# Attention scores of two sequences on four row groups, head sums in their own bank, eps on ScalarE, and new orders on four engines

## Chip, core and metric

One core of a Trainium2 chip. The metric is the device time of one execution in microseconds (us), here as the median of three runs, and for the profile as one execution that the hardware profiler recorded.

## What is computed

32 sequences of 128 tokens, width 128, all float32, through one decoder layer: `x = layernorm(x + mamba(x))`, then `x = layernorm(x + cross_attention(x, ctx))`, then `x = layernorm(x + experts(x))`. In the mamba block the convolution's result is replaced by ones, so its output is `(y * silu(x @ Wz)) @ W_out`, with one `y` of 256 channels by 128 positions for all sequences. The attention has 8 heads of 16, and its softmax goes over the heads, not the keys:

```
scores = einsum('bhqd,bhkd->bhqk', q, k) / sqrt(16)
attn = softmax(scores, axis=1)
```

The expert block sends each token to the best of 8 experts (128 to 512 to 128, exact gelu) and scales the result by its gate.

## The kernel before

The program is written out by hand, engine by engine, with semaphores. The sequences go through in 8 units of 4 (UB); each engine has a function `unit(a)` that lists its steps in order, and steps of neighbouring units overlap (a + 2 is at the mamba product, a at the attention, a - 2 at the routing). Nothing plans the order: what stands earlier in a list goes earlier, and every step waits on semaphores for its inputs and for its buffers to be free.

A prologue computes `y`, the gates `silu(x @ Wz)` (`gates`) and the keys (`keys`). Then, per unit: TensorE `mix` (product with W_out into bank W0), VectorE `ln1`, GpSimd `ln1_power` (eps, power -0.5, shift), ScalarE `normed_x1`, TensorE `turn_x1` (transposition), `queries` (L398), ScalarE `head_queries` (L680: four copies of the queries, each masked to every fourth head). For each of the four sequences j of a unit: TensorE `score` (L422, two products on 64 rows each, into the two banks 0 and 1 or 2 and 3), VectorE `maximum` (L909) over heads and `shift` (L917, into tile E), ScalarE `exps` (L648), TensorE `head_sum` (L431, eight products with the identity, into the first columns of the same banks), VectorE `inverse` (L927), GpSimd `normalize` (L1228), TensorE `context` (L444, on four column tiles). Then `copy_context`, `project` (L456), `ln2`, `ln2_power`, `normed_x2`, `turn_x2` (L469), `route_logits` (L479), and the routing: `best_logit`, `ranks`, `best_rank`, `onehots`, `positions`, `own_positions`, `count`, `gate_score`, `places`, and `scatter`, which writes the tokens by indirect DMA from GpSimd's queue to one list per expert in DRAM.

Of the eight PSUM banks, 0 to 3 hold scores and head sums, W0 (4) the mix, x2 turned, and positions, W1 (5) x1 turned and values, W2 (6) queries, projection and logits, CT (7) the context.

The experts' phase runs over 39 tiles of 128 rows. VectorE's `first_table` (from L1051), made from the counts of the first 5 units (SOON), says where 13 of them lie; SyncE then loads rows (L269) and expert weights (L275) once those units' scatters have landed. Per tile: `turn_rows`, `copy_rows`, `hidden` (L523), `gelu`, `second` (L537), `residual`, a layer norm, and `store`. Two later tables come in fixed steps of that loop.

## Time and profile before

| | us |
|---|---|
| median of 3 runs | 320.21 |
| lowest and highest run | 318.8, 320.41 |
| the profiled execution | 320.17 |
| its span, first to last instruction | 318.4 |

TensorE's granted clock over the span is 0.961 of full speed. In the profile, L422 is line 422 of the kernel, PE is TensorE's products, PEld its weight loads, DVE VectorE, ACT ScalarE, POOL GpSimd, and SPq the queue of SyncE. A float32 product is recorded as two passes, each with a weight load.

### The profile page before, as it was taken

Reading aid. Unit: us, or ns where it says so; the run is one execution under the profiler, and the core shown is the slowest. Engines: PE = TensorE matmul, PEld = TensorE weight load, DVE = VectorE, ACT = ScalarE, POOL = GpSimd, SP = SyncE. Lnnn points to the kernel's source line nnn. Section 1 sums busy time; section 2 is a strip of 40 time slices with the busy share of each in tenths; the row PEclk is TensorE's granted clock in tenths of the full one; section 3 lists DMA queues with packets and bytes.
Section 4 is the critical chain, followed back from the end, with each engine's and each line's share of the span. In section 5 each row is a group of like instructions: output and inputs, shape, how many; then the busy total and the mean of one; then the engine's idle time right before and its main releaser. Section 6 shows DMA issues by size and latency. Waiting matters only on the chain.

```text
span 318.4 us, 7386 instructions
## 1 busy us (share of the span) xinstructions
PE 278.3 (87%) x2324; PEld 220.9 (69%) x2324; DVE 239.2 (75%) x693; ACT 187.1 (59%) x449; POOL 196.9 (62%) x213
## 2 busy tenths in 40 slices
PE   4997769989999999999999989789979799999710
PEld 3453347866787778867787668579879699898710
DVE  4995075789799898997988999766685876768840
ACT  4654644555467465655574654467538577788820
POOL 4316945167576887897878977967242652554671
PEclk9999797999999999999999999999989999999965
DMA  6971020200202802001000000674546887987210
GB/s 163 354 281 33 0 68 0 69 0 2 66 3 47 303 19 83 10 10 50 21 17 2 19 17 19 164 215 109 151 105 178 242 217 212 254 242 215 66 31 1
DMA packets 20790, 32.29 MB, mean 101 GB/s; under 512 B 3758, under 2 KB 10242, under 8 KB 20624
## 3 DMA queue, kind: packets, MB, share of 16 engines
q1 hardware_dynamic: 17984, 27.40, 29.8%
q0 software_dynamic: 2400, 4.30, 3.9%
q8 instruction: 20, 0.33, 0.4%
q10 hardware_dynamic: 368, 0.11, 0.2%
q14 instruction: 18, 0.15, 0.2%
HBM read 26.97 MB, written 5.28 MB: 101 GB/s over the span
## 4 chain that ended last, share of the span: by engine, by line
PE 59%; DVE 21%; ACT 6%; issue 5%; DMA 3%; SPq 2%; POOL 1%; POOLq 1%; ACTq 0%
PE ps L431 17%; PE ps L422 9%; PE ps L523 6%; PE ps L537 5%; PE ps L444 4%; PE ps L375 4%; PE ps L398 3%; PE ps L479 2%; DVE mx L909 2%; DVE E L917 2%; PE ps L406 2%; PE ps L456 2%; ACT late L771 2%; DVE rsd L1145 2%; DVE late L860 2%
## 5 line engine op out<-in xcount | busy, mean ns | idle before, releaser
L1228 POOL TENSOR_TENSOR E<-E,re 128x1024 f32<-128x1024 f32 x31 | 72.8, 2356 | 27.7 <-DVE re L927 27.6
L431 PE MATMUL ps<-E,cst 128*128 128x128 f32 x512 | 65.0, 284 | 5.4 <-ACT E L648 5.4
L431 PEld LDWEIGHTS ps<-E,cst 128*128 128x128 f32 x512 | 61.1, 196 | 8.7 <-ACT E L648 7.0
L1328 POOL DMA_INDIRECT out<-ot,xr x39 | 38.4, 986 | 38.5 <-ACT ot L781 32.1
L648 ACT ACTIVATE E<-E 128x1024 f32<-128x1024 f32 x32 | 33.9, 1059 | 31.5 <-DVE E L917 31.5
L537 PE MATMUL ps<-sz,late 128*128 x312 | 44.1, 285 | 8.9 <-DVE rsd L1145 7.4
L537 PEld LDWEIGHTS ps<-sz,late 128*128 128x128 f32 x312 | 38.6, 195 | 11.8 <-issue 11.1
L771 ACT ACTIVATE late<-ps,late 128x128 f32<-128x128 f32 x156 | 44.5, 381 | 0.1
L523 PE MATMUL ps<-xrT,late 128*128 128x128 f32 x312 | 42.6, 280 | 0.9 <-ACT xrT L763 0.8
L927 DVE RECIPROCAL re<-ps 128x128 f32<-128x128 f32 x32 | 30.6, 958 | 14.9 <-PE ps L431 14.6
L909 DVE TENSOR_REDUCE mx<-ps 128x128 f32<-128x1024 f32 x32 | 39.0, 1217 | 3.4 <-PE ps L422 2.7
L1298 POOL DMA_INDIRECT expert_lists<-x,idx x32 | 33.4, 1043 | 11.4 <-issue 7.7
L523 PEld LDWEIGHTS ps<-xrT,late 128*128 128x128 f32 x312 | 38.8, 195 | 1.8 <-issue 1.3
L917 DVE TENSOR_TENSOR E<-ps,mx 128x1024 f32<-128x1024 f32 x32 | 39.1, 1221 | 0.7
L422 PE MATMUL ps<-qbd,kt 64*128 64x512 f32 x128 | 35.8, 639 | 0.2 <-DVE re L927 0.2
L680 ACT ACTIVATE qbd<-ps,cst 128x512 f32<-128x512 f32 x32 | 19.4, 688 | 12.5 <-PE ps L398 12.5
L1136 DVE SCALAR_TENSOR_TENSOR xb<-late,xr 128x128 f32<-128x128 f32 x39 | 13.7, 350 | 16.5 <-PE ps L523 16.4
L763 ACT ACTIVATE xrT<-ps 128x128 f32<-128x128 f32 x39 | 10.9, 280 | 23.9 <-PE ps L512 23.5
L1238 POOL TENSOR_TENSOR sz<-sz,yd 128x512 f32<-128x512 f32 x12 | 14.8, 1268 | 11.9 <-DVE sz L943 11.9
L781 ACT ACTIVATE ot<-rsd,nb,rs 128x128 f32<-128x128 f32 x39 | 17.9, 513 | 3.9 <-DVE nb L1169 3.9
L375 PEld LDWEIGHTS ps<-wout,sz 128*128 128x128 f32 x128 | 15.0, 191 | 6.0 <-issue 5.0
L341 PE MATMUL ps<-E,wz 128*128 128x512 f32 x32 | 18.2, 698 | 0.5 <-DMA E<-in_x_t 0.5
(187 smaller groups left out, 429.1 us busy)
## 6 DMA issues: line engine op xcount, KB each, us to landing
late<-in_w1b SPq DMA_DIRECT2D x39, 322.0 KB, 3.0
xr<-expert_lists SPq DMA_DIRECT2D x39, 65.0 KB, 2.8
E<-in_x_t SPq DMA_DIRECT2D x8, 256.0 KB, 6.2
qbd<-in_ctx_t SPq DMA_DIRECT2D x8, 256.0 KB, 6.5
xk<-in_x_tok SPq DMA_DIRECT2D x8, 256.0 KB, 3.1
ct_in<-in_ctx_t SPq DMA_DIRECT2D x8, 256.0 KB, 3.0
sz<-in_w SPq DMA_DIRECT2D x1, 2048.0 KB, 9.2
out<-ot,xr POOLq DMA_INDIRECT x39, 3.5
```

The lines of the kernel that those rows point to most:

```text
L422: last = mm(ps[:, 2 * (j % 2) + hh, :], kt[half, u, j * P:(j + 1) * P], qbd[half, u % 2, :, j, :], start=True, stop=True)
L431: last = mm(ps[:, 2 * (j % 2), 0:P], ident, E[:, j, h, :], start=(h == 0), stop=(h == H - 1))
L523: last = mm(ps[:, t % 2, c * P:(c + 1) * P], w1t[:, t % NX, c * P:(c + 1) * P], xrT[:, t % NQ, :], start=True, stop=True)
L537: last = mm(ps[:, 2 + t % 2, 0:P], hT[:, t % GT, c * P:(c + 1) * P], w2s[:, bass.ds(e * FF + c * P, P)], start=(c == 0), stop=(c == FC - 1))
L648: A(E[:, j, :, :], E[:, j, :, :], ACT.Exp).then_inc(S["exp_ready"], 1)
L771: last = A(hT[:, t % GT, c * P:(c + 1) * P], ps[:, t % 2, c * P:(c + 1) * P], ACT.Gelu, bias=w1t[:, t % NX, FF + c:FF + c + 1])
L909: link(V.tensor_reduce(mx[:, j % 2, :], ps[:, pp:pp + 2, :].rearrange("p g (h q) -> p q (g h)", h=4), AX.X, ALU.max))
L917: V.tensor_tensor(E[:, j, :, :], ps[:, pp:pp + 2, :].rearrange("p g (h q) -> p (g h) q", h=4), mx[:, j % 2, :].unsqueeze(1).to_broadcast([ ...
L927: V.reciprocal(re[:, j % 2, :], ps[:, 2 * (j % 2), 0:P]).then_inc(S["recip_ready"], 1)
L1228: G.tensor_tensor(E[:, j, :, :], E[:, j, :, :], re[:, j % 2, :].unsqueeze(1).to_broadcast([P, H, P]), ALU.mult).then_inc(S["attn_ready"], 1)
L1298: G.indirect_dma_start(out=lists, out_offset=bass.IndirectOffsetOnAxis(ap=idx[:, u % 2, t:t + 1], axis=0), in_=x2[:, u % 2, t, :], in_offs ...
L1328: G.indirect_dma_start(out=out, out_offset=bass.IndirectOffsetOnAxis(ap=xr[:, t % NR, P + 1:ROW].bitcast(U32), axis=0), in_=ot[:, t % NO, ...
```

## The change

- `score(u, j)` becomes `scores(u, k)`: the two sequences 2k and 2k + 1, each as four products on 32 rows and 256 columns, row group g into bank g. All four banks 0 to 3 hold one pair; it waits until the pair before has been shifted.
- Two masked query copies in place of four (HV is 2), in four buffers in place of two.
- The head sums go to bank 4 (SM), one at a time. W0 is bank 5 and takes what W1 held; the keys go to banks 4 and 7, the experts' outputs to 3 and 4.
- eps is added by ScalarE (`variance_x1`, `variance_x2`), but for the last unit's second norm.
- The lists of all four engines are reordered, the waits with them; `first_table` moves from the unit's list to VectorE's tail.

The diff; unchanged lines are left out at "...", the indentation is cut, and the list of semaphores gains `ln1_sum`:

```diff
--- before
+++ after
@@ line 34 @@
-HV = H // 2
+HV = 2
+RG = P // (HV * DH)
@@ line 101 @@
-W0, W1, W2, CT = ps[:, 4, :], ps[:, 5, :], ps[:, 6, :], ps[:, 7, :]
+SM, W0, W2, CT = ps[:, 4, 0:P], ps[:, 5, :], ps[:, 6, :], ps[:, 7, :]
+pair = ps[:, 0:RG, :].rearrange("p g (v k q) -> p (g v) k q", v=HV, k=2)
@@ line 118 @@
-ones_c = cst[:, o:o + 1]; o += 4
+eps_c = cst[:, o + 2:o + 3]; o += 4
@@ line 140 @@
-qbd = sb("qbd", [P, 2, HV, UB, P]); kt = sb("kt", [P, UN, UT])
+NB = H // HV
+qbd = sb("qbd", [P, NB, HV, UB, P]); kt = sb("kt", [P, UN, UT])
@@ line 194 @@
 def rows_turned():
-    return W1[:, 0:P]
+    return ps[:, 2, 0:P]
 def stored(t):
@@ line 347 keys @@
-        mm(ps[:, 5 + 2 * (u % 2), :], wqkvo[:, 1, :], ck[:, u, :], start=True, stop=True).then_inc(S["k_ready"], 1)
+        mm(ps[:, 4 + 3 * (u % 2), :], wqkvo[:, 1, :], ck[:, u, :], start=True, stop=True).then_inc(S["k_ready"], 1)
     def router_turn():
@@ line 367 mix @@
-            at_least(pe, S["ln1_var"], u)
-            at_least(pe, S["x2T_copied"], u - 3)
-            at_least(pe, S["placed"], u - 3)
+            at_least(pe, S["x1T_copied"], u)
@@ line 380 turn_x1, queries @@
-            if u == 0:
-                pe.wait_ge(S["k_copied"], UN - 1)
...
+            at_least(pe, S["x2T_copied"], u - 2)
...
-                last = tr(W1[:, b * P:(b + 1) * P], x1[:, b, :], ident)
+                last = tr(W0[:, b * P:(b + 1) * P], x1[:, b, :], ident)
...
     def queries(u):
...
-            at_least(pe, S["ln2_sum"], u - 1)
+            at_least(pe, S["diff_ready"], u - 2)
@@ line 401 values, score, head_sum @@
-            pe.wait_ge(S["x1T_copied"], u + 1)
+            pe.wait_ge(S["ln1_sum"], min(u + 2, UN))
+            at_least(pe, S["placed"], u - 2)
...
-                last = mm(W1[:, b * P:(b + 1) * P], ct_in[:, u % 2, b * P:(b + 1) * P],
+                last = mm(W0[:, b * P:(b + 1) * P], ct_in[:, u % 2, b * P:(b + 1) * P],
...
-    def score(u, j):
...
-        if real(u):
-            i = UB * u + j
-            if j == 0:
+    def scores(u, k):
...
+        if real(u):
+            if k == 0:
...
-            at_least(pe, S["recip_ready"], i - 1)
-            for hh in range(2):
-                half = slice(hh * P // 2, (hh + 1) * P // 2)
-                last = mm(ps[:, 2 * (j % 2) + hh, :], kt[half, u, j * P:(j + 1) * P], qbd[half, u % 2, :, j, :],
-                          start=True, stop=True)
+            at_least(pe, S["shifted"], UB * u + 2 * k)
+            for j in (2 * k, 2 * k + 1):
+                for g in range(RG):
+                    rows = slice(g * HV * DH, (g + 1) * HV * DH)
+                    last = mm(pair[:, g * HV:(g + 1) * HV, j % 2, :], kt[rows, u, j * P:(j + 1) * P],
+                              qbd[rows, u % NB, :, j, :], start=True, stop=True, tile_position=(g * HV * DH, 0))
...
     def head_sum(u, j):
...
-            pe.wait_ge(S["exp_ready"], UB * u + j + 1)
+            i = UB * u + j
+            pe.wait_ge(S["exp_ready"], i + 1)
+            at_least(pe, S["recip_ready"], i)
...
-                last = mm(ps[:, 2 * (j % 2), 0:P], ident, E[:, j, h, :], start=(h == 0), stop=(h == H - 1))
+                last = mm(SM, ident, E[:, j, h, :], start=(h == 0), stop=(h == H - 1))
...
     def context(u, j):
@@ line 451 project @@
-            pe.wait_ge(S["qbd_ready"], min(u + 2, UN))
+            pe.wait_ge(S["qbd_ready"], min(u + 3, UN))
@@ line 461 turn_x2 @@
-            pe.wait_ge(S["ln1_var"], min(u + 4, UN))
+            pe.wait_ge(S["v_copied"], min(u + 3, UN))
...
-            if u == SOON:
-                pe.wait_ge(S["table_ready"], 1)
@@ line 473 route_logits @@
-            pe.wait_ge(S["qbd_ready"], min(u + 3, UN))
@@ line 483 positions @@
+            pe.wait_ge(S["ln1_sum"], min(u + 5, UN))
+            pe.wait_ge(S["x1T_copied"], min(u + 4, UN))
+            if u == SOON:
+                pe.wait_ge(S["table_ready"], 1)
@@ line 500 counts, turn_rows @@
+        pe.wait_ge(S["x2T_copied"], min(units + 1, UN))
...
     def turn_rows(t):
...
-                pe.wait_ge(S["v_copied"], UN)
+                pe.wait_ge(S["shifted"], UB * UN)
@@ line 516 hidden @@
-                pe.wait_ge(S["recip_ready"], UB * UN - 1)
+                pe.wait_ge(S["shifted"], UB * UN)
@@ line 530 second, TensorE unit @@
         e = pe.value_load(tab[0:1, 1, t:t + 1], min_val=0, max_val=NE - 1)
         if t == 0:
             pe.wait_ge(S["experts_in"], 16)
+        if t == 1:
             pe.wait_ge(S["recip_ready"], UB * UN)
         at_least(pe, S["res_ready"], t - 1)
         pe.wait_ge(S["gelu"], t + 1)
         for c in range(FC):
-            last = mm(ps[:, 2 + t % 2, 0:P], hT[:, t % GT, c * P:(c + 1) * P],
+            last = mm(ps[:, 3 + t % 2, 0:P], hT[:, t % GT, c * P:(c + 1) * P],
                       w2s[:, bass.ds(e * FF + c * P, P)], start=(c == 0), stop=(c == FC - 1))
         last.then_inc(S["y_ready"], 1)
     def unit(a):
-        head_sum(a, 1)
-        turn_x1(a + 1)
-        score(a, 2)
+        context(a - 1, 3)
         queries(a + 1)
         if a == -1:
             gates(UN - 1)
             keys(UN - 1)
-        positions(a - 2)
-        score(a, 3)
+        head_sum(a, 1)
+        project(a - 1)
         mix(a + 2)
         context(a, 0)
-        values(a + 1)
-        if a == SOON + 1:
-            counts(0, SOON)
         head_sum(a, 2)
-        head_sum(a, 3)
-        score(a + 1, 0)
-        turn_x2(a - 1)
-        score(a + 1, 1)
-        route_logits(a - 1)
         if a == -2:
             router_turn()
             gates(UN - 3)
@@ line 566 TensorE unit @@
             router_product()
             gates(UN - 2)
             keys(UN - 2)
+        scores(a + 1, 0)
         context(a, 1)
+        positions(a - 2)
+        head_sum(a, 3)
+        values(a + 1)
         context(a, 2)
-        context(a, 3)
         head_sum(a + 1, 0)
-        project(a)
+        turn_x2(a - 1)
+        scores(a + 1, 1)
+        route_logits(a - 1)
+        turn_x1(a + 2)
     for u in range(UN - 3):
         gates(u)
@@ line 579 TensorE tail @@
         unit(a)
     z = UN - 1
+    counts(0, SOON)
+    context(z - 1, 3)
     head_sum(z, 1)
-    score(z, 2)
-    positions(z - 2)
-    score(z, 3)
+    project(z - 1)
     context(z, 0)
     head_sum(z, 2)
+    context(z, 1)
+    positions(z - 2)
+    head_sum(z, 3)
     turn_rows(0)
-    head_sum(z, 3)
+    context(z, 2)
     turn_x2(z - 1)
     hidden(0)
     turn_rows(1)
     route_logits(z - 1)
-    context(z, 1)
-    context(z, 2)
     context(z, 3)
     hidden(1)
     turn_rows(2)
@@ line 639 ScalarE @@
     def copy_keys(u):
...
-        A(kt[:, u, :], ps[:, 5 + 2 * (u % 2), :], ACT.Identity).then_inc(S["k_copied"], 1)
+        A(kt[:, u, :], ps[:, 4 + 3 * (u % 2), :], ACT.Identity).then_inc(S["k_copied"], 1)
     def exps(u, j):
...
+    def variance_x1(u):
...
+        if real(u):
+            act.wait_ge(S["ln1_var"], u + 1)
+            at_least(act, S["ln1_rstd"], u)
+            A(ve[:, :], mv[:, :, 1], ACT.Identity, bias=eps_c).then_inc(S["ln1_eps"], 1)
...
+    def variance_x2(u):
...
+        if real(u) and u < UN - 1:
+            act.wait_ge(S["ln2_var"], u + 1)
+            at_least(act, S["ln2_rstd"], u)
+            A(ve2[:, :], mv2[:, :, 1], ACT.Identity, bias=eps_c).then_inc(S["ln2_eps"], 1)
     def normed_x1(u):
@@ line 669 copy_x1T, head_queries @@
-            A(x1T[:, :], W1, ACT.Identity).then_inc(S["x1T_copied"], 1)
+            A(x1T[:, :], W0, ACT.Identity).then_inc(S["x1T_copied"], 1)
     def head_queries(u):
...
-            at_least(act, S["scores"], UB * (u - 1))
+            at_least(act, S["scores"], 2 * (u - NB + 1))
...
-                last = A(qbd[:, u % 2, v_, :, :], W2, ACT.Identity, scale=hmask[:, v_:v_ + 1])
+                last = A(qbd[:, u % NB, v_, :, :], W2, ACT.Identity, scale=hmask[:, v_:v_ + 1])
...
     def copy_values(u):
@@ line 688 copy_values @@
-              W1, ACT.Identity).then_inc(S["v_copied"], 1)
+              W0, ACT.Identity).then_inc(S["v_copied"], 1)
     def copy_context(u):
@@ line 728 ScalarE unit @@
                 A(even, df[:, :, :], ACT.Tanh, scale=0.5).then_inc(S["gate_exp"], 1)
     def unit(a):
-        head_queries(a)
-        if a == 0:
+        variance_x1(a + 2)
+        route_exp(a - 2)
+        normed_x2(a - 1)
+        exps(a + 1, 0)
+        copy_values(a + 1)
+        keep_x1(a + 1)
+        normed_x1(a + 2)
+        if a == -2:
+            gate(UN - 2)
+            copy_keys(UN - 2)
+        copy_x2T(a - 1)
+        copy_x1T(a + 2)
+        exps(a + 1, 1)
+        copy_context(a)
+        head_queries(a + 2)
+        if a == -2:
             gate(UN - 1)
             copy_keys(UN - 1)
             nc.scalar.preload_act_table_set("exp_and_others")
-        exps(a - 1, 2)
-        copy_values(a)
-        exps(a - 1, 3)
-        normed_x2(a - 2)
-        copy_x2T(a - 2)
-        exps(a, 0)
-        keep_x1(a)
-        route_exp(a - 2)
-        copy_context(a - 1)
-        exps(a, 1)
-        normed_x1(a + 1)
-        if a == -1:
-            gate(UN - 2)
-            copy_keys(UN - 2)
-        copy_x1T(a + 1)
+        exps(a + 1, 2)
+        variance_x2(a)
+        exps(a + 1, 3)
     for u in range(UN - 2):
         gate(u)
         copy_keys(u)
-    for a in range(-2, UN):
+    for a in range(-2, UN - 1):
         unit(a)
     def copy_rows(t):
@@ line 782 ScalarE tail @@
           scale=rs3[:, q:q + 1]).then_inc(S["out_ready"], 1)
     z = UN - 1
-    exps(z, 2)
-    exps(z, 3)
-    copy_rows(0)
+    route_exp(z - 2)
     normed_x2(z - 1)
     copy_x2T(z - 1)
+    copy_rows(0)
     copy_rows(1)
     route_exp(z - 1)
     copy_context(z)
@@ line 904 VectorE maximum, shift @@
     def maximum(u, j):
...
-            dve.wait_ge(S["scores"], UB * u + j + 1)
-            pp = 2 * (j % 2)
-            link(V.tensor_reduce(mx[:, j % 2, :], ps[:, pp:pp + 2, :].rearrange("p g (h q) -> p q (g h)", h=4),
-                                 AX.X, ALU.max))
+            dve.wait_ge(S["scores"], 2 * u + j // 2 + 1)
+            link(V.tensor_reduce(mx[:, j % 2, :], pair[:, :, j % 2, :].rearrange("p h q -> p q h"), AX.X, ALU.max))
     def shift(u, j):
...
-            pp = 2 * (j % 2)
...
-            V.tensor_tensor(E[:, j, :, :], ps[:, pp:pp + 2, :].rearrange("p g (h q) -> p (g h) q", h=4),
+            V.tensor_tensor(E[:, j, :, :], pair[:, :, j % 2, :],
@@ line 924 inverse @@
-            V.reciprocal(re[:, j % 2, :], ps[:, 2 * (j % 2), 0:P]).then_inc(S["recip_ready"], 1)
+            V.reciprocal(re[:, j % 2, :], SM).then_inc(S["recip_ready"], 1)
     def last_weights():
@@ line 951 ln1 @@
-            link(V.tensor_tensor(xs[:, :, :], W0.rearrange("p (b d) -> p b d", b=UB),
-                                 xk[:, u % 2, :].rearrange("p (b d) -> p b d", b=UB), ALU.add))
+            V.tensor_tensor(xs[:, :, :], W0.rearrange("p (b d) -> p b d", b=UB),
+                            xk[:, u % 2, :].rearrange("p (b d) -> p b d", b=UB),
+                            ALU.add).then_inc(S["ln1_sum"], 1)
+            dve.wait_ge(S["ln1_sum"], u + 1)
...
     def ln2(u):
@@ line 1097 VectorE unit @@
         places(FULL2, REST, cn[:, 8, :], cn[:, 11, 1:2])
     def unit(a):
-        if a == -1:
+        if a == -2:
             early_gate(0)
             early_gate(1)
             router()
-        shift(a - 1, 2)
-        maximum(a - 1, 3)
-        shift(a - 1, 3)
-        ln1(a + 1)
-        if a == SOON + 2:
-            first_table()
-        if a == -1:
+        inverse(a, 1)
+        ln2(a - 1)
+        best_rank(a - 2)
+        ln1(a + 2)
+        if a == -2:
             router_kept()
-        inverse(a - 1, 2)
-        inverse(a - 1, 3)
-        maximum(a, 0)
-        shift(a, 0)
-        best_logit(a - 2)
-        maximum(a, 1)
-        best_rank(a - 2)
-        shift(a, 1)
+        inverse(a, 2)
+        maximum(a + 1, 0)
+        own_positions(a - 2)
+        shift(a + 1, 0)
+        count(a - 2)
+        inverse(a, 3)
+        maximum(a + 1, 1)
+        shift(a + 1, 1)
         gate_score(a - 2)
-        count(a - 2)
-        inverse(a, 0)
-        ln2(a - 1)
-        inverse(a, 1)
-        maximum(a, 2)
-        own_positions(a - 2)
...
-    for a in range(-2, UN):
+        inverse(a + 1, 0)
+        maximum(a + 1, 2)
+        best_logit(a - 1)
+        maximum(a + 1, 3)
+        shift(a + 1, 2)
+        shift(a + 1, 3)
...
+    for a in range(-2, UN - 1):
         unit(a)
     def with_bias(t):
@@ line 1142 residual @@
-        V.scalar_tensor_tensor(rsd[:, q, :], ps[:, 2 + t % 2, 0:P], xr[:, t % NR, P:P + 1],
+        V.scalar_tensor_tensor(rsd[:, q, :], ps[:, 3 + t % 2, 0:P], xr[:, t % NR, P:P + 1],
@@ line 1170 VectorE tail @@
                                ALU.mult).then_inc(S["shift3"], 1)
     z = UN - 1
-    shift(z, 2)
-    maximum(z, 3)
-    shift(z, 3)
+    first_table()
+    inverse(z, 1)
+    ln2(z - 1)
+    best_rank(z - 2)
     inverse(z, 2)
+    own_positions(z - 2)
+    count(z - 2)
     inverse(z, 3)
     last_weights()
+    gate_score(z - 2)
     best_logit(z - 1)
     with_bias(0)
     best_rank(z - 1)
@@ line 1243 GpSimd ln1_power @@
     def ln1_power(u):
...
-            pool.wait_ge(S["ln1_var"], u + 1)
+            pool.wait_ge(S["ln1_eps"], u + 1)
...
-            G.tensor_scalar(ve[:, :], mv[:, :, 1], EPS, None, ALU.add).then_inc(S["ln1_eps"], 1)
-            pool.wait_ge(S["ln1_eps"], u + 1)
@@ line 1254 ln2_power @@
     def ln2_power(u):
...
-            pool.wait_ge(S["ln2_var"], u + 1)
...
-            G.tensor_scalar(ve2[:, :], mv2[:, :, 1], EPS, None, ALU.add).then_inc(S["ln2_eps"], 1)
+            if u == UN - 1:
+                pool.wait_ge(S["ln2_var"], u + 1)
+                G.tensor_scalar(ve2[:, :], mv2[:, :, 1], EPS, None, ALU.add).then_inc(S["ln2_eps"], 1)
@@ line 1274 onehots @@
+            at_least(pool, S["counted"], u)
@@ line 1302 GpSimd unit @@
     def unit(a):
         if a == -2:
             gate(2)
-        ln2_power(a - 1)
-        normalize(a, 1)
-        places(a - 2)
-        scatter(a - 2, 0)
         normalize(a, 2)
-        normalize(a, 3)
-        ranks(a - 1)
         ln1_power(a + 2)
         if a == -2:
             for u in range(3, UN - 1):
                 gate(u)
         if a == -1:
             gate(UN - 1)
+        places(a - 2)
+        normalize(a, 3)
+        scatter(a - 2, 0)
+        normalize(a + 1, 0)
+        scatter(a - 2, 1)
+        ranks(a - 1)
+        normalize(a + 1, 1)
         onehots(a - 1)
-        scatter(a - 2, 1)
-        normalize(a + 1, 0)
+        ln2_power(a)
     for a in range(-2, UN - 1):
         unit(a)
@@ line 1331 GpSimd tail @@
             oob_is_err=False).then_inc(final_out[t % NO], 16)
     z = UN - 1
-    ln2_power(z - 1)
-    normalize(z, 1)
+    normalize(z, 2)
     places(z - 2)
     scatter(z - 2, 0)
-    normalize(z, 2)
     scatter(z - 2, 1)
     ranks(z - 1)
     onehots(z - 1)
@@ line 1365 constants @@
-rest[:, 0], rest[:, 1] = 1.0, -0.5
+rest[:, 0], rest[:, 1], rest[:, 2] = 1.0, -0.5, EPS
```

## Rows read from the trace of the kernel before

**Rows 1.** The page, part 1: busy time of each engine.
```profile
PE 278.3 (87%) x2324; PEld 220.9 (69%) x2324; DVE 239.2 (75%) x693; ACT 187.1 (59%) x449; POOL 196.9 (62%) x213
```

**Rows 2.** Windows, one unit. Columns: us; busy of PE, PEld, DVE, ACT, POOL; PEclk, DMA, GB/s.
```profile
117.43:138.42 20.99, 20.99 (x202) 16.29 (x202) 18.63 (x42) 12.60 (x24) 17.40 (x20) 1.00 0.13 38
```

**Rows 3.** The chain of waits through that unit: start us, us, what.
```profile
118.49 1.98 PE ps L375 x16
120.47 0.57 PE ps L444 x16
121.04 1.09 PE ps L406 x8
122.13 3.68 PE ps L431 x32
...
126.87 0.59 PE ps L469 x4
...
128.52 0.99 PE ps L479 x8
129.51 1.45 PE ps L444 x48
...
132.94 0.89 PE ps L456 x8
...
137.23 1.06 PE ps L398 x2
```

**Rows 4.** TensorE's instructions in order of time, of a score and a context.
```profile
117.36 0.70 PE L422 MATMUL ps<-qbd,kt 64*128 64x512 f32 x2
...
117.89 0.60 PE L422 MATMUL ps<-qbd,kt 64*128 64x512 f32 x2
...
120.40 0.32 PE L444 MATMUL ps<-E,vbd 128*32 128x128 f32 x4
```

**Rows 5.** VectorE's instructions in order of time, same unit.
```profile
119.01 1.22 DVE L909 TENSOR_REDUCE mx<-ps 128x128 f32<-128x1024 f32 x1
120.26 1.22 DVE L917 TENSOR_TENSOR E<-ps,mx 128x1024 f32<-128x1024 f32 x1
121.40 0.68 DVE L954 TENSOR_TENSOR xs<-ps,xk 128x512 f32<-128x512 f32 x1
...
132.97 0.96 DVE L927 RECIPROCAL re<-ps 128x128 f32<-128x128 f32 x1
133.87 0.69 DVE L964 TENSOR_TENSOR xs<-ps,x1r 128x512 f32<-128x512 f32 x1
...
136.00 0.96 DVE L927 RECIPROCAL re<-ps 128x128 f32<-128x128 f32 x1
```

**Rows 6.** Last units: the chain of waits, and one row of TensorE's timeline (183.92).
```profile
184.46 0.07 DVE cn L1054
...
186.71 0.04 DVE tb L1036
...
183.92 3.82 PE L431 MATMUL ps<-E,cst 128*128 128x128 f32 x32
...
207.44 0.50 PE ps L469 x4
...
214.72 1.15 PE ps L537 x8
```

**Rows 7.** Groups of instructions over the span: busy us, mean ns | idle before.
```profile
L1228 POOL TENSOR_TENSOR E<-E,re 128x1024 f32<-128x1024 f32 x31 | 72.8, 2356 | 27.7 <-DVE re L927 27.6
...
L648 ACT ACTIVATE E<-E 128x1024 f32<-128x1024 f32 x32 | 33.9, 1059 | 31.5 <-DVE E L917 31.5
...
L680 ACT ACTIVATE qbd<-ps,cst 128x512 f32<-128x512 f32 x32 | 19.4, 688 | 12.5 <-PE ps L398 12.5
...
L387 PE MATMUL ps<-cst,x 128*128 128x128 f32 x32 | 4.8, 273 | 1.7 <-ACT kt L642 1.7
...
L672 ACT ACTIVATE x1T<-ps 128x512 f32<-128x512 f32 x8 | 4.8, 598 | 9.4 <-PE ps L387 9.4
```

More of the change, by code:

```diff
@@ L176, in decoder_program @@
             "router_mm "
-            "z_ready z_gated g_ready mixed ln1_var ln1_eps ln1_rstd ln1_shift x1_ready x1_kept x1T_ready "
+            "z_ready z_gated g_ready mixed ln1_sum ln1_var ln1_eps ln1_rstd ln1_shift x1_ready x1_kept x1T_ready "
             "x1T_copied q_ready qbd_ready k_ready k_copied v_ready v_copied "
```

## Prediction

> **What bounds the kernel now.** The page comes first: TensorE is busy for 278.3 us and VectorE for 239.2 [rows 1], so a share of the whole says little, and I went by stages. The windows show one unit of the attention phase, from one `score` to the same one of the next unit, as 20.99 us with TensorE busy for all of it, VectorE for 18.63, GpSimd for 17.40, ScalarE for 12.60 [rows 2]. The units before and after look the same. So TensorE paces that phase, with two engines close behind. The experts' phase, from about 215 us on, keeps its loop but for a bank number and its first waits.
>
> The chain of waits gives the unit's pieces, all on TensorE with hardly a gap [rows 3]: a `score` 1.06 (from 117.43, where the window opens, to `mix` at 118.49; four in a unit, 4.24), `mix` 1.98, a `context` alone 0.57 and three together 1.45, `values` 1.09, two `head_sum` in a row 3.68 (1.84 each) and one behind a `context` 1.98 (130.96 to 132.94), `turn_x2` 0.59, `route_logits` 0.99, `project` 0.89, `queries` 1.06.
>
> **Scores on four row groups.** A `score` is two products on 64 rows, each of two passes over 512 columns. The instructions show both row halves at once: two passes lie inside 0.70 us, and the other two, 0.53 later, inside 0.60 [rows 4]. `context`, on four column tiles, shows four passes inside 0.32 us [rows 4], so four tiles can run beside each other where the tiles are columns. The new call makes two sequences on four row groups, each group a pass of 256 columns, half as long. If the four run together it is 2 sequences x 2 passes x 0.265 (half of 0.53) = 1.06 us per call, two calls a unit: 2.12 for 4.24. The trace has no four-row-group product, so bounds: from 0.84, if the 0.11 by which the first pair of passes outlasts the second (0.70, 0.60; read as an exposed weight load) is hidden twice, to 4.24, where four groups run singly. I take 1.06, since both kinds of tiling that the rows show run side by side in full. Saved per unit: 2.12 us.
>
> **What is given back on TensorE.** The four `context` no longer stand together: 4 x 0.57 = 2.28 for 0.57 + 1.45 = 2.02, so 0.26. The trace shows why: the one that stands alone costs 0.09 more than a third of three. By the Trainium skill (TensorEngine Tiling, Key Properties) a change of tiling mode drains the engine; scores now switch twice a unit and not four times, so by that rule the two would nearly cancel and the sum would be 0.2 us a unit better. `queries` now stands one `context` (0.57) behind `turn_x1`; ScalarE's copy between them takes 0.60 [rows 7], and two handoffs that I assume to be 0.15 together, so TensorE waits about 0.2. `head_sum` four times at 1.84 to 1.98 is as before. Unit: 20.99 - 2.12 + 0.26 + 0.2 = 19.3; with the next part I take 19.4, 1.6 less.
>
> **Does VectorE keep up?** From successive starts, a `maximum` costs 1.25, a `shift` 1.14, a reciprocal 0.90, a layer norm 2.13 [rows 5]. 4 x 2.39 + 4 x 0.90 + 2 x 2.13 = 17.4, and the routing's small operations bring it to the 18.63 busy of rows 2, 18.8 with the gaps between chained ones: under 19.4 by 0.6. But one call's banks are now both sequences' only banks, so the order counts. I laid both engines out by these durations, in three stretches.
> (1) From the end of `scores(a+1,0)` to the start of `scores(a+1,1)`, which waits for `shift(a+1,1)`: VectorE two maxima, two shifts, a reciprocal, small ones: 2 x 2.39 + 0.90 + 0.5 + a handoff = 6.4; TensorE context, positions, head_sum, values, context, head_sum, turn_x2: 0.57 + 0.14 (138.29 to the window's end) + 1.95 + 1.09 + 0.57 + 1.98 + 0.59 = 6.9. A `head_sum` is put between 1.84 and 1.98 by what stands before it.
> (2) From the end of `scores(a+1,1)` to the end of `head_sum(a+1,1)`: TensorE logits 0.99, turn_x1 0.59, context 0.57, the wait 0.2, queries 1.06, head_sum 1.88 = 5.3; VectorE 2 x 2.39 and the best logit, some 0.4 of the 1.3 that the small operations take = 5.2.
> (3) To the next `scores(a+2,0)`: TensorE 0.89 + 1.9 + 0.57 + 1.98 + 1.06 = 6.4; VectorE 2 x (0.90 + 2.13) + 0.1 = 6.2.
> With the call between (1) and (2), which no stretch holds, TensorE needs 6.9 + 1.06 + 5.3 + 6.4 = 19.7 by this, 19.3 by the subtraction above (some pieces here carry a switch twice). I take 19.4, between them. TensorE leads each stretch, by 0.5, 0.1 and 0.2: it just holds.
>
> **ScalarE and GpSimd.** The masked copies fall from four to two, at 0.688 each [rows 7]: 1.4 us of ScalarE's time a unit. Against it stand two eps additions on four columns, at most the 0.60 of a 512-column copy each and surely less. No time is saved by this alone, as ScalarE idles 8 us a unit; but queued on it behind `copy_x1T` is now `exps(a+1,1)`, for which `head_sum(a+1,1)` waits: copy 0.60 and exponential 1.06 [rows 7] against context and queries 0.57 + 0.2 + 1.06, so it is in time by about 0.1. GpSimd loses the two additions, at most 0.5 a unit of its 17.40; it keeps four `normalize` at 2.36 [rows 7] and four row scatters, and with the gaps between its DMA issues (1.5, an estimate) it fills about 18.4 of 19.4. Counted from the end of `scores(a+1,0)`, its scatters now wait for `gate_score` until 6.6 us; `normalize(a+1,0)` ends at 11.7, and its `context` starts at 16. The new waits of `values` on `placed` and on ln1's sum are met 1 us early. `head_sum` in one bank waits for the previous reciprocal: 0.9 + 0.14, with at least 2 us of other TensorE work between. All hidden.
>
> **Start.** `turn_x1(0)` loses its wait for the keys, because W0 is no longer their bank. TensorE idled 1.7 us there [rows 7], but ScalarE still copies keys before `copy_x1T(0)`, so only the transposition goes: 0.59 and a handoff, 0.7 us gained, bounds 0 and 1.7.
>
> **The last two units.** Today `first_table` stands on VectorE from 184.46 to 186.75 [rows 6], ahead of reciprocals for which TensorE's next `score` waits. `head_sum(5,3)` ends at 167.8 (125.81, where the pair of rows 3 ends, and two units), `head_sum(6,3)` at 187.74 [rows 6]: 19.9 us, though that unit has no `mix`. Changed, it takes 19.4 - 1.98 = 17.4: gain 2.5. The table (2.3 us) moves behind `shift(7,3)`, ahead of `inverse(7,1)`; `head_sum(7,2)` waits for that: counted from the end of `scores(7,0)`, TensorE is through with `context(7,0)` at 12.9, VectorE with `shift(7,3)` at 13.4, with the table at 15.7 and with the reciprocal at 16.6. TensorE stands still for about 3.8 us. So unit 7, from `head_sum(6,3)` to `head_sum(7,3)`, is laid out at 19.3 us where it is 19.7 today (to 207.44 [rows 6]): gain 0.4. From there to the first `second` is 7.3 us today (214.72 [rows 6]). Changed, `context(7,2)` waits for GpSimd: `onehots(5)` and `ln2_power(6)` hold it until 21.0, then `normalize(7,2)` takes 2.36, to 23.3, where `head_sum(7,3)` ended at 21.8: 1.6 lost. Then `hidden(0)` waits for two copies of ScalarE behind `turn_x2(6)`, since `copy_rows(0)` now stands behind the 0.60 of `copy_x2T(6)`: 0.9 lost. Together 2.5. SP's row loads and weights wait for the table and for `scatter(4,1)`; both come about 9 us earlier than now, so they stay ahead of `hidden(0)`. The experts' phase keeps its length.
>
> **Sum.** 0.7 + 6 units x 1.6 + 2.5 + 0.4 - 2.5 = 10.7. The profiled execution took 320.17 (span 318.4 and 1.8 around it), a hair under the median of 320.21: 320.17 - 10.7 = 309.5.
>
> **Rivals.**
> A. VectorE's order decides. The margins of 0.1 in (2) and on ScalarE are within what a handoff varies; once lost, each waits on the other every unit. Period 20.2 instead of 19.4: 6 x 0.8 = 5 us lost, 314.5. For it: 18.63 busy today. Against: VectorE has 0.6 a unit to catch up. The Trainium skill (TensorEngine Tiling, PSUM Bottleneck) warns of the same thing, that tiling hastens TensorE but not the reading of its banks; the trace agrees in that `maximum` and `shift` are half of VectorE's unit.
> B. Slower: four row groups run at the pace of two, writing four banks of 128 partitions at once, which no row shows. A call then takes 2.12, 16 calls 17 us more: 326.5. It decides from a call of about 1.7 us. Against it stands that both tilings seen are fully concurrent.
> C. The weight loads of the four groups follow each other. 16 loads a call at some 0.11 make 1.8 us: 16 x 0.75 = 12, 321.5, no change.
> D. The hand-over to the experts, a chain through all four engines in a new order, costs one more pause as long as the first: 3.8 us, 313.3. For it speaks that VectorE's and GpSimd's work of unit 6 is now heaped behind the table; against it, that `hidden(0)` needs little of that work.
>
> **Chances.** Forecast (306 to 313) 0.55, A 0.17, D 0.08, C 0.06, B 0.10, and 0.04 for a period near VectorE's 18.8, 305. A measurement of this kernel tells about 0.5% from no change, 1.6 us: faster 0.84, same 0.06, slower 0.10. The range reaches from the best case to most of A: 304.5 to 317.
>
> **What would show it.** Right: a call of `scores` about 1.06 with its passes in fours, units of 19.4, TensorE over 97% busy in them, VectorE 96%, a pause of some 4 us before `head_sum(7,2)`, the first `second` near 204. Wrong: a call over 1.7; TensorE waiting for `shift` each unit (A); a first `second` near 204 but an experts' phase longer than now (D).

## The result, and the profile after

| | before | after |
|---|---|---|
| median of 4 runs, us | 319.98 | 311.10 |
| lowest and highest | 318.80, 320.41 | 309.44, 311.95 |
| the profiled execution | 320.17 | 311.95 |
| its span | 318.4 | 310.1 |

The ratio is 0.9727, interval 0.9691 to 0.9763: 2.7% faster. The forecast was 309.5 with a range of 304.5 to 317; of the 10.7 us expected, the medians show 8.9 and the two spans 8.3.

The page of the changed kernel, part 1, as in [rows 1]:

```profile
PE 265.6 (86%) x2452; PEld 221.8 (72%) x2452; DVE 236.6 (76%) x693; ACT 180.5 (58%) x448; POOL 192.7 (62%) x198
```

One unit in the windows, columns as in [rows 2], from one `scores(a+1,0)` to the next:

```profile
113.23:132.37 19.14, 19.03 (x221) 16.12 (x220) 18.16 (x42) 11.83 (x23) 17.20 (x19) 1.00 0.13 43
```

The unit has gone from 20.99 to 19.14 us, and TensorE is still busy for all but 0.11 of it. The chain of waits through it, start, us and what, answers to [rows 3] (L423 `scores`, L447 `context`, L434 `head_sum`, L407 `values`, L470 `turn_x2`, L387 `turn_x1`, L689 `copy_x1T`, L398 `queries`, L459 `project`, L376 `mix`):

```profile
113.23 1.07 PE ps L423 x16
114.31 0.57 PE ps L447 x16
...
115.12 1.89 PE ps L434 x16
117.01 0.89 PE ps L407 x8
...
120.46 0.44 PE ps L470 x4
120.89 1.07 PE ps L423 x16
121.97 0.99 PE ps L479 x8
122.96 0.50 PE ps L387 x4
...
123.48 0.61 ACT x1T L689
124.09 0.04 issue
124.13 1.13 PE ps L398 x2
125.26 1.87 PE ps L434 x16
127.13 0.89 PE ps L459 x8
128.02 1.79 PE ps L376 x16
```

A call of `scores` is 1.07 where the two `score` it replaces took 2.12. The one step that isn't TensorE's is the copy L689; a `context` runs beside it, so it costs 0.1 us. The instructions in order of time show sixteen passes of 32 rows by 256 columns inside 1.15 us, where four of 64 rows by 512, for one sequence, took 1.13 (117.36 to 118.49 in [rows 4]):

```profile
113.16 1.15 PE L423 MATMUL ps<-qbd,kt 32*128 32x256 f32 x16
```

The span by stretches, read from the first and last instructions of `head_sum` and `second` in both traces:

| stretch | before | after | gained | forecast |
|---|---|---|---|---|
| to the first `head_sum` | 47.0 | 44.1 | 2.9 | 0.7 |
| to the end of `head_sum(5,3)` | 120.8 | 111.2 | 9.6 | 9.6 |
| unit 6 | 19.9 | 17.3 | 2.6 | 2.5 |
| unit 7 | 19.7 | 21.4 | -1.7 | 0.4 |
| to the first `second` | 7.3 | 10.6 | -3.4 | -2.5 |
| to the end | 103.6 | 105.5 | -1.9 | 0 |

The gains are taken before rounding. In the middle the sum came out as forecast, but not by its terms. The forecast took six units at 1.6. The traces show four full units that are 1.86 shorter each (7.4), a first distance from `head_sum(0,3)` to `head_sum(1,3)` that is 2.7 shorter (20.4 to 17.7), and a unit 0, from its first `head_sum` to its last, that is 0.6 longer (16.4 to 17.0). The ends did not come out. The last units in the timeline (start, us, engine, line; in brackets the idle time before it and what ended it):

```profile
186.96 3.75 PE L434 MATMUL ps<-E,cst 128*128 128x128 f32 x16 [3.85 <-DVE re L942]
...
190.64 1.08 PE L447 MATMUL ps<-E,vbd 128*32 128x128 f32 x16
...
196.41 0.18 DVE L1026 RECIPROCAL x<-r 128x4 f32<-128x4 f32 x1
...
197.39 1.10 POOL L1317 DMA_INDIRECT expert_lists<-x,idx  x1 [2.94 <-DVE x L1026]
...
203.19 0.31 POOL L1300 TENSOR_SCALAR oh<-below 128x32 bf16<-128x32 f32 x1
...
203.55 0.19 PE L494 MATMUL ps<-base_b,ones_b 128*128 128x32 bf16 x1 [2.48 <-POOL oh L1300]
...
204.62 1.15 PE L543 MATMUL ps<-sz,late 128*128 x8 [0.76 <-issue]
```

The pause ahead of `head_sum(7,2)` is 3.85 us, forecast 3.8, and it ends with the reciprocal behind the table. But this `head_sum` then takes 3.75 instead of 1.98, and the `context` behind it 1.08 instead of 0.6. The windows of the changed kernel say why: in the first the granted clock (the 1.00 or 0.52 after the five busy times) has fallen to half, the 1.2 GHz level, during the pause (from 185.2 us).

```profile
185.00:192.00 7.00, 5.04 (x39) 4.43 (x40) 4.72 (x19) 2.17 (x6) 4.31 (x6) 0.52 0.15 37
```

```profile
205.00:209.00 4.00, 4.00 (x24) 4.00 (x24) 2.47 (x16) 1.33 (x6) 2.54 (x6) 0.59 0.01 3
```

At the second one, behind the pause ahead of `positions(6)` (L494), it was at half again, over the first tiles of the experts' phase. That pause is a chain: `gate_score(5)` (L1026) stands on VectorE behind `last_weights`, GpSimd's `scatter(5)` (L1317) waits 2.94 us for it, and `onehots(6)` (L1300), queued behind four of those scatters, comes late for TensorE.

The start is the reverse case. Us 34 to 38 of before, and of after:

```profile
34.00:38.00 4.00, 3.93 (x5) 1.63 (x6) 0.00 (x0) 2.12 (x5) 4.00 (x4) 0.57 0.00 0
```

```profile
34.00:38.00 4.00, 4.00 (x21) 2.58 (x20) 0.00 (x0) 3.53 (x5) 4.00 (x5) 1.00 0.00 0
```

Before, the clock was at half behind TensorE's wait for the keys, and the products there took 1.6 times as long (`queries` 1.79 us for 1.13, the `gates` behind it 2.75 for 1.72). After, the wait for the keys (1.69) is gone and so is the stretch. TensorE still stands idle there for 1.21 us, ahead of `queries(0)`, until ScalarE's copy of x1 turned has ended, and the clock stays full behind that.

### The profile page after: what moved, and what is told of

The parts are those of the page before. It is cut to its first block, busy times and chain, and to the rows that moved or that the text cites. A ratio compares the mean times of both kernels' runs of the same rounds, so it can differ in the third digit from the quotient of the medians.

```text
span 310.1 us, 7671 instructions
## 1 busy us (share of the span) xinstructions
PE 265.6 (86%) x2452; PEld 221.8 (72%) x2452; DVE 236.6 (76%) x693; ACT 180.5 (58%) x448; POOL 192.7 (62%) x198
## 4 chain that ended last, share of the span: by engine, by line
PE 53%; DVE 19%; issue 7%; POOL 6%; ACT 5%; SPq 4%; DMA 3%; POOLq 1%; ACTq 0%
PE ps L434 17%; PE ps L543 6%; PE ps L528 5%; PE ps L423 5%; PE ps L376 4%; PE ps L447 4%; PE ps L398 3%; DMA late<-in_w1b 3%; POOL E L1247 2%; DVE E L932 2%; PE ps L479 2%; POOL expert_lists L1317 2%; DVE rsd L1160 2%; DVE late L878 2%; DVE mx L926 1%
## 5 line engine op out<-in xcount | busy, mean ns | idle before, releaser
L434 PE MATMUL ps<-E,cst 128*128 128x128 f32 x512 | 67.9, 287 | 7.5 <-DVE re L942 3.9
L434 PEld LDWEIGHTS ps<-E,cst 128*128 128x128 f32 x512 | 61.8, 198 | 15.8 <-ACT E L651 9.5
L1317 POOL DMA_INDIRECT expert_lists<-x,idx x32 | 32.1, 1003 | 16.5 <-issue 8.7
L932 DVE TENSOR_TENSOR E<-ps,mx 128x1024 f32<-128x1024 f32 x32 | 38.4, 1220 | 0.7
L1151 DVE SCALAR_TENSOR_TENSOR xb<-late,xr 128x128 f32<-128x128 f32 x39 | 13.7, 350 | 17.8 <-PE ps L528 17.7
L447 PE MATMUL ps<-E,vbd 128*32 128x128 f32 x512 | 21.1, 283 | 0.5 <-POOL E L1247 0.4
L423 PE MATMUL ps<-qbd,kt 32*128 32x256 f32 x256 | 19.3, 417 | 0.0
L344 PE MATMUL ps<-E,wz 128*128 128x512 f32 x32 | 17.2, 662 | 0.3 <-DMA E<-in_x_t 0.3
L447 PEld LDWEIGHTS ps<-E,vbd 128*32 128x32 f32 x512 | 12.2, 110 | 6.3 <-issue 3.2
```

The lines of the kernel that those rows point to most:

```text
L423: last = mm(pair[:, g * HV:(g + 1) * HV, j % 2, :], kt[rows, u, j * P:(j + 1) * P], qbd[rows, u % NB, :, j, :], start=True, stop=True, til ...
L434: last = mm(SM, ident, E[:, j, h, :], start=(h == 0), stop=(h == H - 1))
L447: last = mm(CT[pair * 2 * DH:(pair + 1) * 2 * DH, j * P:(j + 1) * P], vbd[:, u % 2, j, at:at + 2 * DH], E[:, j, 2 * pair + odd, :], start= ...
L932: V.tensor_tensor(E[:, j, :, :], pair[:, :, j % 2, :], mx[:, j % 2, :].unsqueeze(1).to_broadcast([P, H, P]), ALU.subtract).then_inc(S["shi ...
L1317: G.indirect_dma_start(out=lists, out_offset=bass.IndirectOffsetOnAxis(ap=idx[:, u % 2, t:t + 1], axis=0), in_=x2[:, u % 2, t, :], in_offs ...
```

## Experiments

Every edit is made to the changed kernel and every ratio is to the kernel before, on the same chip. "The unit" is the distance between `head_sum(a,3)` in the middle of the attention phase. The runs were made in four groups, and the changed kernel itself ran again in two of them. The other two, with the runs on row groups, masked copies, doubled scores, eps and keys, have no changed kernel beside them; there the profiles decide.

> The changed kernel itself, to have its own spread and a second profile beside the edits. Both theories: 311 us, ratio to the kernel before 0.973. My theory of the tail says that two pauses of TensorE, 3.9 us ahead of head_sum(7,2) and 2.5 us ahead of positions(6), recur in this profile within 0.3 us, with the granted clock at half behind each, as they are set by the order of the lists. If they are chance, they differ by over 1 us.

309.71 us, ratio 0.9695 (0.966 to 0.9729); unit 19.13. The first pause recurs: 3.86 us, with the clock at half from 188.1. The second does not: `positions(6)` waits for nothing here, since TensorE comes to it late. `hidden(0)` had waited 1.86 us for its expert weights, and the clock was at half from 198.4 to 201.8, ahead of `positions(6)` and not behind it. The distance from `head_sum(7,3)` to the first `second` is 10.75 us all the same, where the first profile has 10.64. So this distance recurs, and the place of the wait in it does not.

> The changed kernel a third time, beside the next run on the same chip: 309.5 to 311, ratio to the kernel before 0.970 to 0.973.

311.73 us, 0.9758 (0.9715 to 0.9802), above the 311 expected; the same unit, and both pauses as in the profile above (3.87 and 2.46). Up to 172.5 us the three profiled executions of this kernel agree within 0.2 us. In the second of them, that of a0_changed_again, the clock is at half from 188.1 and not from 185.2, and `head_sum(7,2)` takes 2.5 us instead of 3.75. Its span is 307.9 instead of 309.9: unit 7 is 0.8 shorter and the part behind the first `second` 1.2. So what the pause costs varies by execution: effects of 1 us need two groups or a mark in the trace.

**What is the scores' packing worth?** Two row groups of 64 rows and 512 columns, with four masked copies, all new orders kept. VectorE's reading of the banks follows (left out here), and with HV the buffers of the copies fall from four to two:

```diff
-HV = 2
+HV = H // 2
...
-last = mm(pair[:, g * HV:(g + 1) * HV, j % 2, :], kt[rows, u, j * P:(j + 1) * P],
+last = mm(ps[:, 2 * (j % 2) + g, :], kt[rows, u, j * P:(j + 1) * P],
```

> The changed kernel with the scores on two row groups of 64 rows and 512 columns again, four masked copies, all else (orders, head sums in a bank of their own, two sequences per call) as changed. Theory: the packing is the gain. A call takes 2.12 for 1.07, the period goes from 19.13 to 21.2 and the time up by 16 x 1.06 = 17, to 327, so slower than the kernel before. Rival: the orders and the bank of the head sums carry a good part of the gain, then the period stays under 20.5 and the time under 318.

330.52 us, 1.033 (1.0267 to 1.0392): slower than before, so without the packing and the halved copies the orders and the bank of the head sums bring no gain, and the rival is out. The unit is 21.9 us, where 21.2 was expected. Its chain of waits (L424 `scores`, L698 the masked copies, L460 `project`):

```profile
108.81 1.92 PE ps L424 x8
...
113.68 0.59 ACT ctT L716
114.27 0.72 ACT qbd L698 x2
114.99 0.30 issue
115.30 1.29 ACT qbd L698 x2
116.59 0.14 issue
116.73 1.13 PE ps L460 x8
```

A call is 1.92 for 1.07, 1.7 of the 2.8 us. The other 1.1 is a thing that I had costed at nothing: `project` now waits for ScalarE's copies. To separate the two, four row groups with two further masked copies into a spare tile:

```diff
+spare = sb("spare", [P, HV, UB, P])
...
+at_least(act, S["qbd_ready"], u)
+for v_ in range(HV):
+    A(spare[:, v_, :, :], W2, ACT.Identity, scale=hmask[:, v_:v_ + 1])
```

> The changed kernel with ScalarE's masked query copies doubled again, from two to four: the two extra ones go to a tile that nothing reads, but project waits for all four, as in the kernel before. The four row groups stay. Theory: project waits for the copies, and of the 2.8 us that the two-row-group run added to a unit some 1.1 came from there. So the unit goes from 19.1 to about 20.2 us, seven units make 7 us, and the time is near 317 us (ratio about 0.99), with a pause ahead of project that ends with ScalarE's copy. Rival: the two further copies (some 0.6 us each) are hidden beside TensorE's head sums and projections, as my prediction costed the halved copies (no time saved by that part alone): the unit stays under 19.4 us and the time under 312.5 us. Between the two the share of the copies is read from the unit's length.

318.27 us, 0.9935 (0.99 to 0.9971). The unit is 20.2 us, 1.1 longer, and its chain shows the place (L699 the spare copies, L701 the real ones):

```profile
129.17 0.59 ACT ctT L719
129.76 0.74 ACT spare L699 x2
130.50 0.28 issue
130.79 1.29 ACT qbd L701 x2
132.08 0.14 issue
132.21 1.13 PE ps L460 x8
```

1.7 from the calls and 1.1 from the copies are the 2.8 of the run before. So the theory held: with four copies a unit is 1.1 us longer and the kernel is 0.65% faster than before, where the changed one is 2.7% faster. So most of the gain hangs on the halved copies as well, since in this order ScalarE's `copy_context` and `head_queries` stand just ahead of `project`.

**Does TensorE pace the unit, or VectorE's order (rival A)?** Each pair's scores made twice:

```diff
-for j in (2 * k, 2 * k + 1):
+for j in (2 * k, 2 * k + 1, 2 * k, 2 * k + 1):
```

> The changed kernel makes every score product twice, with the same result. Theory: TensorE paces the unit, so each of the 16 calls adds its full second time, 0.96 without a new switch of tiling: 15.4 us, 326. Rival: VectorE paces it, waiting for scores only half the time, and less than 60% of it is seen: under 320.

323.28 us, 1.0113 (1.0078 to 1.0147). A call is 1.94 us, 0.87 more, and the unit 20.87, 1.74 more, which is two calls. The expected 326 had taken 0.96 a call. Nothing of the added work is hidden, so TensorE sets the length. The opposite test takes work away: `mix` makes only the first of its two products, so that half of the mamba sum is left out.

```diff
-for c in range(2):
+for c in range(1):
```

> mix makes only the first of its two products per sequence (half of the mamba sum is left out), so TensorE has 0.9 us less a unit. Theory: TensorE paces with VectorE 0.3 to 0.4 behind, so 0.3 to 0.5 of the 0.9 is seen, the period ends near 18.7 and the time 2 to 4 us lower, 307.5. Rival 1: TensorE alone paces, all 0.9 is seen, period 18.2 and 304.5. Rival 2: VectorE paces already, nothing, 310.

309.57 us, 0.9691 (0.9646 to 0.9736). The unit is 18.75. Of the 0.9 us taken from it only 0.38 came out. Its window, and a part of its chain of waits:

```profile
114.20:132.90 18.70, 18.29 (x210) 15.24 (x209) 17.96 (x42) 11.94 (x24) 17.10 (x18) 1.00 0.13 43
```

```profile
118.37 0.74 issue
119.11 0.31 POOL expert_lists L1317
119.42 1.09 issue
...
121.50 2.38 POOL E L1247
```

TensorE is now idle for 0.4 us a unit, and the chain of waits through this stretch lies on GpSimd alone: 17.10 busy, the rest gaps between its DMA issues. So the expected size came (18.7), but by the other engine: the theory named VectorE. The prediction had GpSimd filled for 18.4 and VectorE for 18.8. The next bound lies some 0.4 us below the present unit, on GpSimd's queue; VectorE, busy for 17.96 of 18.70, is not far behind. In time the run is 2.2 us under the changed kernel of its group (311.73).

**Is eps on ScalarE worth anything?** Both additions back on GpSimd:

```diff
-    variance_x1(a + 2)
...
-    variance_x2(a)
...
-pool.wait_ge(S["ln1_eps"], u + 1)
+pool.wait_ge(S["ln1_var"], u + 1)
 at_least(pool, S["x1_ready"], u)
+G.tensor_scalar(ve[:, :], mv[:, :, 1], EPS, None, ALU.add).then_inc(S["ln1_eps"], 1)
+pool.wait_ge(S["ln1_eps"], u + 1)
...
-if u == UN - 1:
+if True:
```

> The changed kernel with both eps additions back on GpSimd (two a unit). Theory: GpSimd has about 1.5 us a unit to spare and waits for gate_score in each, so the period stays 19.13 and the time rises by under 0.5. Rival: GpSimd is as tight as TensorE and each addition with its handoff (0.3) lengthens the unit: 8 x 0.6 = 5 us, 315.

310.83 us, 0.9729 (0.9692 to 0.9766), unit 19.13: no difference that can be told. In the present unit GpSimd has slack enough for the additions, so this part of the change is worth nothing that these runs show.

**Where does the start's gain come from?** The wait for the keys put back:

```diff
+if u == 0:
+    pe.wait_ge(S["k_copied"], UN - 1)
```

> In the changed kernel turn_x1(0) waits again for the copy of the seventh keys. The first head_sum started at 47.0 before and at 44.0 changed. Theory: the wait makes TensorE's pause long enough that the granted clock falls behind it, as in the kernel before from 34.4 to 37.9, so the first head_sum comes back to 46.5 to 47 and the time rises by 2.5 to 3, to 313. Rival: the wait costs its transposition alone, 0.7 us, the clock in this stretch stays full, and the 3 us came from the copies of the queries (two for four) and the order: 310.5 to 311.5.

313.12 us, 0.9774 (0.9729 to 0.9818). The first `head_sum` starts at 46.9 instead of 44.1, and the clock's half stretch is back:

```profile
34.00:38.00 4.00, 4.00 (x6) 1.70 (x7) 0.00 (x0) 1.27 (x2) 4.00 (x5) 0.57 0.01 4
```

So nearly all of the 2.9 us gained at the start hangs on this one wait.

**The hand-over: is `gate_score(5)` the culprit?** It goes ahead of `last_weights`:

```diff
 best_rank(z - 2)
+gate_score(z - 2)
 inverse(z, 2)
...
 last_weights()
-gate_score(z - 2)
```

> VectorE's gate_score(5) stands behind best_rank(5) instead of behind last_weights. Theory: GpSimd's scatter(5,0) waits for gate_score(5) until 197.4 and holds onehots(6), for which positions(6) and the first second wait; so the scatters start 3 us earlier, the pause of 2.5 us ahead of positions(6) goes, the first second starts 2 us earlier and the time falls by 2, to 309. Rival: the start of the experts' phase is set by the loads of rows and weights or by the table load of ScalarE and gelu, then the first second moves by under 0.5 us and the time stays at 311.

308.68 us, 0.9658 (0.9611 to 0.9706). From `head_sum(7,3)` to the first `second` 8.6 us instead of 10.6. The time alone would not decide: the intervals of this ratio and of the changed kernel's beside it (0.966 to 0.9729) overlap. Again, in the group of a2_changed_third:

> gate_score(5) early, a second time. Theory: the 1 us seen the first time (308.68 for 309.71) is the pause ahead of positions(6), less what the table load of ScalarE and gelu give back; it recurs, 1 to 1.5 us under the changed kernel. Rival: it was spread, then the two medians lie within 0.5 us.

308.16 us, 0.9652 (0.9614 to 0.969), 1.0 and 3.6 us under the changed kernel beside it in the two groups; here the intervals lie apart. The 3.6 is more than the 1 to 1.5 expected, and not all of it is the edit: the changed kernel's profile beside it has the clock at half from 185.2 to 192.0, this one only from 187.0 to 190.4. What recurs is the distance to the first `second`, 8.7 us. In the timeline the scatters follow their indices at once, and `positions(6)` waits for nothing:

```profile
194.30 1.10 POOL L1317 DMA_INDIRECT expert_lists<-x,idx  x1 [0.29 <-POOL idx L1309]
...
200.48 0.18 PE L494 MATMUL ps<-base_b,ones_b 128*128 128x32 bf16 x1
```

This version has the lowest median of the study.

**The pause of unit 7: can it be avoided by the order?** `inverse(7,1)` ahead of the table:

```diff
-first_table()
 inverse(z, 1)
+first_table()
```

> first_table stands behind inverse(7,1) instead of ahead of it. Theory: the pause of 3.9 us ahead of head_sum(7,2) shrinks to 1.4, the low clock behind it goes or is halved (its cost was 1.7 us in head_sum(7,2)), a shorter pause of about 2 us comes ahead of head_sum(7,3) instead; head_sum(7,3) ends 2 us earlier, time 309. Rival: SyncE's row and weight loads, which wait for the table and now come 0.95 us later, decide: hidden(0) waits for its weights and the time is 311 to 312.

313.29 us, 0.9802 (0.9773 to 0.9832): no gain but a loss, 3.6 us against the 309.71 of a0_changed_again beside it, so the theory fell, and the loss is larger than the rival's (311 to 312). `head_sum(7,2)` does start at 184.4 instead of 187.0. But the reciprocal releases GpSimd's `normalize` into the table's first steps. Timeline of VectorE, and of GpSimd:

```profile
184.34 0.16 DVE L1033 TENSOR_SCALAR cni<-cn 1x8 int32<-1x8 f32 x1
184.53 2.49 DVE L1034 CAST cn<-cni 1x8 f32<-1x8 int32 x1
187.06 0.16 DVE L1073 TENSOR_TENSOR_SCAN cn<-cn 1x8 f32<-1x8 f32 x1
```

```profile
184.64 2.36 POOL L1247 TENSOR_TENSOR E<-E,re 128x1024 f32<-128x1024 f32 x1
```

A cast of 8 elements takes 2.49 us, as long as the `normalize` beside it; in the changed kernel the same cast takes 0.16:

```profile
183.72 0.16 DVE L1034 CAST cn<-cni 1x8 f32<-1x8 int32 x1
```

The table ends 3.1 us later, 2.3 of it by the cast and the rest by the reciprocal ahead of it, and so the routing and SP's loads of weights, which wait for it, come later. TensorE's timeline shows both:

```profile
192.00 0.21 PE L494 MATMUL ps<-base_b,ones_b 128*128 128x32 bf16 x1 [4.31 <-POOL oh L1300]
...
199.34 1.16 PE L528 MATMUL ps<-xrT,late 128*128 128x128 f32 x8 [2.27 <-DMA late<-in_w1b]
```

The pause ahead of `head_sum(7,2)` has shrunk to 1.34 us, but one of 4.31 now stands ahead of `positions(5)`, and the clock is at half there as well, from 191.8. Both edits of VectorE's tail together:

> Both edits. Theory: the two gains add where they are different waits of one chain: 3 to 4 us, 307.5, ratio 0.961. Rival (the loads decide): the better of the two alone or worse, 309 to 311.

314.0 us, 0.9825 (0.9794 to 0.9856), where 307.5 was expected: the gains do not add. The same cast takes 2.47 us. The earlier `gate_score` still shortens the distance from `head_sum(7,3)` to the first `second` (9.0 us for 10.7 with the table's edit alone), but unit 7 is 1.9 us longer than there.

## Why the prediction held, and where it did not

- **The mechanism held.** A call 1.07 (forecast 1.06), the unit 19.14 (19.4 taken, 19.3 by the subtraction), TensorE over 97% busy in it (99%) and VectorE 95% (forecast 96), no wait for `shift`. Rival B (a call of 2.12) and C (1.8) are out by the call, A by the doubled scores: the order of VectorE gives TensorE no wait. The unit gained 1.86 us where the sum took 1.6; that the stretch up to `head_sum(5,3)` gained just the 9.6 forecast is luck, by the other terms in the table's reading above.
- **What was given back.** The four separate `context` cost 0.57 each, as laid out, so 0.26 is given back; `queries` waits 0.1 (forecast 0.2). Three pieces that I took as unchanged got shorter, by 0.54 together: `mix` 1.79 for 1.98, `values` 0.89 for 1.09 and `turn_x2` 0.44 for 0.59. Others got longer, by some 0.4 together: the four head sums by 0.15, `positions` 0.11, `queries` 0.07, `turn_x1` 0.06. In the kernel before, each of the three shorter ones stood right behind a `score` or a `context`, here behind `project` or a `head_sum`. By the Trainium skill (TensorEngine Tiling (Array Packing), Key Properties) a change of tiling mode drains the engine. The trace agrees for these three, which no longer follow a tiled step. No run isolates it. The unit is 0.2 us under the 19.3 of the subtraction, the amount that the prediction had named by that rule; but it is what is left of these gains and losses, and so does not bear the rule out.
- **"No time is saved by this alone" failed.** Of the masked copies I counted ScalarE's idle share. What decides is the place in its queue: `project` waits for the last of them. With four copies the unit is 1.1 us longer. The sum was not hurt, because the change makes two, but the text gave the whole gain of the unit to the row groups.
- **Start: 0.7 forecast, 2.9 measured, nearly all of it on the wait for the keys.** The term left out what the pause did to the clock behind it: `queries(0)` starts 1.2 us earlier (0.3 of which is there ahead of the wait), and it and the `gates` behind it are 1.7 us shorter at the full clock. The measured gain even lies outside the bounds of 0 and 1.7.
- **Unit 7: +0.4 forecast, -1.7 measured.** The pause was right (3.8 and 3.85); the 2.1 us missing are the `head_sum` and the `context` at half clock behind it (1.8 and 0.4). In the profile of a0_changed_again, where the clock fell later, unit 7 is 20.5 and the loss 0.8.
- **Hand-over: -2.5 forecast, -3.4 measured.** Of the two losses laid out, `hidden(0)` waiting for ScalarE's copies is there (0.94, forecast 0.9), but `context(7,2)` waits at most 0.2 us for GpSimd, not 1.6. What ended last was `gate_score(5)` behind `last_weights`, shown by moving it, worth 1.9 to 2.0 us. This is D, by a smaller amount, and the sign given for it came: a first `second` at 204.6 with a longer experts' phase. That the weights stay ahead of `hidden(0)` held in the first profile and failed in that of a0_changed_again, by 1.86 us.
- **"The experts' phase keeps its length": 1.9 us longer.** From the first to the second `second` 2.8 us pass at half clock, where the executions without it take 2.0. TensorE also waits six times for expert weights between 237 and 262 us, 2.6 us together, where the kernel before has no such wait; the cause stays open. This account doesn't close either, as the kernel before has a stretch at half clock of its own, from 235.8 to 239.2. The other two profiles of the changed kernel are 0.5 and 1.7 us longer here than before.

Against the two spans the forecast missed by 2.4 us, the sum of two errors of opposite sign: some 2.2 too little gained at the start, 4.8 too much from unit 7 on. That the time lies within 1.6 us of the median is thus partly luck. The larger part of both, 1.7 us of the first and 2.9 of the second, is one effect, TensorE's clock behind a pause.

## What to carry to other kernels

Cost a pause of a busy TensorE twice: its length, and the work behind it at the lower clock; the same holds for a pause that a change removes. Take the second cost from a like pause in the rows: behind the 3.85 us ahead of `head_sum(7,2)` it was 2.2 us, behind the 1.21 us ahead of `queries(0)` nothing, and between executions of one kernel unit 7 differed by 0.8 us with it. An engine's idle share doesn't make a step free: look at who waits for the last instruction of its queue, and when. Before an instruction is moved ahead of another engine's release, see what that engine will start and what it will run beside.

## What the hardware showed unexpectedly

VectorE's cast of 1x8 took 2.49 and 2.47 us beside a GpSimd product with both inputs in SBUF, and 0.16 without. In both runs it ended within 0.03 us of that product. By the Trainium skill (SBUF — State Buffer, Who interferes with whom) a cast in SBUF can take the port pair that VectorE shares with GpSimd, and the one that comes second is blocked until the other has finished. The trace agrees in the length; in the order it does not: by the recorded starts the cast came first, by 0.11 and 0.09 us, and yet it was the one held up. Which of them held the pair isn't settled by the records, and no run isolates the cause.

The two-row-group call ran at 1.92 us for 8 passes of 512 columns where 16 passes of 256 took 1.07, and a second set of those 16 behind the first added 0.87: four row groups run beside each other in float32, with four banks written at once.
